# Expert layers on tokens sorted by their pair of experts, in 168 slots of 512 tokens instead of 256 dense passes

## The diff under test

The experts no longer run on all tokens. The 64 tiles are cut into two groups of 32 tiles (4096 tokens). In each layer each group is sorted by the pair of experts that its tokens use (six classes), so that a block of 512 sorted tokens holds mostly one class and needs two experts; where classes meet in a block, more are needed, and at most five such extra ones occur per group. So a group in a layer takes 8 x 2 + 5 = 21 slots of one expert on 512 tokens. The eight phases (4 layers x 2 groups) run in the order layer 0 group 0, layer 0 group 1, layer 1 group 0, and so on: 168 slots, written out without loops. In a phase the five extras come first, then 16 regular slots.

- Sorting: while a phase runs, DVE makes the next phase's classes, places and plan in its slots 4 to 8 (`route_offsets`, `route_shares`, `route_classes`, `route_places`, `route_needs`, `route_plan`), PE counts by two products (`count`), and POOL then writes all 32 tiles to their new places in DRAM (`d_rows`) by 32 indirect DMAs of 128 rows of 544 bytes each (`scatter`): 512 bytes of token, then shares, number, mean and deviation.
- Loads: SP loads the sorted group back into SBUF once per phase (`load_stage`, 2.23 MB), each block of 512 rows once more as the input of its slots (`load_rows`, 0.28 MB), and for each slot the weights of the expert that the plan names (`load_slot`, 0.92 MB in two DMAs), from a table `d_w` in DRAM into which all prepared weights are stored (`prepare`, `store_weights`). Four weight buffers (`WB`) and three row buffers are used.
- The products: `down` keeps the three fp32r products for f = 0, 1 (`SPLIT`), and takes one product in plain float32 for each of f = 2, 3, from `hf`, which ACT writes once; so the cast and half of the subtraction on DVE are gone.
- In an extra slot DVE reads the block's number from the plan into a register, and adds in two instructions of 512 elements.
- At the end the tokens go home by 64 indirect DMAs (`send_home`), and `finish` loads the experts' result from DRAM (`moe`, 0.26 MB per step of four tiles) where before it read `st.state`.
- `attention` starts with the load of the tokens alone, not of the first layer's weights too; before it, the semaphores of the earlier stages are cleared and all engines meet once.

The core of the diff (`+` lines of `experts` in the order of the file):

```diff
+GTILES = TILES // 2
+GBLOCKS = GTILES // CHUNK
+PAIRS = [(0, 1), (0, 2), (0, 3), (1, 3), (1, 2), (2, 3)]
+CLASSES = len(PAIRS)
+HOLDS = [(0, 1, 2), (0, 3, 4), (1, 4, 5), (2, 3, 5)]
+EXTRAS = CLASSES - 1
+GROUPS_OF = EXTRAS + GBLOCKS
+GSLOTS = EXTRAS + 2 * GBLOCKS
+NSLOTS = NPHASES * GSLOTS
+NBLOCKS = NPHASES * GROUPS_OF
...
-    hs = [sb(f"mo_h_{k}", [P, 2, FT, W], F32R) for k in ("high", "low")]
+    h = sb("mo_h", [P, SPLIT, W])
+    hf = sb("mo_h_whole", [P, 2, FT - SPLIT, W])
+    hs = [sb(f"mo_h_{k}", [P, 2, SPLIT, W], F32R) for k in ("high", "low")]
...
+    def block_of(s):
+        m, r = divmod(s, GSLOTS)
+        j = r if r < EXTRAS else EXTRAS + (r - EXTRAS) // 2
+        return m * GROUPS_OF + j, 0 if r < EXTRAS else (r - EXTRAS) % 2
...
+            def load_slot(s):
+                n, k = block_of(s)
+                m = phase(n)
+                g, l = m % 2, m // 2
+                col = 2 * GBLOCKS + n % GROUPS_OF if real(n) < 0 else k * GBLOCKS + real(n)
+                if s % GSLOTS == 0:
+                    sp.wait_ge(plan_ready, m + 1)
+                    for p in range(2):
+                        sp.wait_ge(w_out[p], 48 * (l + 1) * EXPERTS // 2)
+                wait(sp, yT_ready, s - WB + 1)
+                w = planned(g, col, EXPERTS - 1)
+                src = d_w[ds(w + l * EXPERTS, 1)].rearrange("o p n -> p (o n)")
+                sp.dma_start(wr[s % WB][:].bitcast(F32), src[:, 0:WPART]).then_inc(w_in[s % WB], 16)
+                sp.dma_start(wf[s % WB][:], src[:, WPART:WROW]).then_inc(w_in[s % WB], 16)
+            def load_rows(n):
+                m = phase(n)
+                g, b = m % 2, real(n)
+                wait(sp, xh_ready, n - 2)
+                if b < 0:
+                    b = planned(g, 2 * GBLOCKS + EXTRAS + n % GROUPS_OF, GBLOCKS - 1)
+                src = d_rows[ds(b * CHUNK + g * GTILES, CHUNK)]
+                sp.dma_start(row[n % 3][:], src.rearrange("t p c -> p t c")).then_inc(row_in[n % 3], 16)
+            def load_stage(m):
+                g = m % 2
+                sp.wait_ge(scattered, 16 * GTILES * (m + 1))
+                sp.dma_start(stage[g][:], d_rows[g * GTILES:(g + 1) * GTILES].rearrange("t p c -> p t c"))\
+                    .then_inc(stage_in[g], 16)
...
+            for s in range(NSLOTS):
+                n, k = block_of(s)
+                m, r = divmod(s, GSLOTS)
+                if r == 0:
+                    sp.wait_ge(plan_ready, m + 1)
+                    load_stage(m)
+                    load_rows(n)
+                    load_rows(n + 1)
+                if k == 0 and phase(n + 2) == m:
+                    load_rows(n + 2)
...
+            def scatter(q):
+                g = q % 2
+                pool.wait_ge(idx_ready, q + 1)
+                for t in range(GTILES):
+                    nc.gpsimd.indirect_dma_start(d_rows.rearrange("t p c -> (t p) c"),
+                                                 bass.IndirectOffsetOnAxis(idx[g][:, t:t + 1], 0),
+                                                 stage[g][:, t, :], None).then_inc(scattered, 16)
+            def send_home(m):
+                g = m % 2
+                pool.wait_ge(home_ready, g + 1)
+                for b in range(GBLOCKS):
+                    pool.wait_ge(y_taken, m * GSLOTS + EXTRAS + 2 * b + 2)
+                    for t in range(b * CHUNK, (b + 1) * CHUNK):
+                        nc.gpsimd.indirect_dma_start(d_y.rearrange("t p c -> (t p) c"),
+                                                     bass.IndirectOffsetOnAxis(home[g][:, t:t + 1], 0),
+                                                     stage[g][:, t, 0:C], None).then_inc(y_out, 16)
...
+                    bias = wf[s % WB][:, WTAIL + f:WTAIL + f + 1]
+                    if f < SPLIT:
+                        nc.scalar.activation(h[:, f, :], U[f], ACT.Gelu, bias=bias)
+                        nc.scalar.activation(hs[0][:, s % 2, f, :], U[f], ACT.Gelu, bias=bias).then_inc(h_ready, 1)
+                    else:
+                        nc.scalar.activation(hf[:, s % 2, f - SPLIT, :], U[f], ACT.Gelu, bias=bias).then_inc(h_ready, 1)
...
+                if b < 0:
+                    at = dve.value_load(plan[g][0:1, 2 * GBLOCKS + EXTRAS + n % GROUPS_OF:
+                                                2 * GBLOCKS + EXTRAS + n % GROUPS_OF + 1],
+                                        min_val=0, max_val=GBLOCKS - 1)
+                    nc.vector.tensor_tensor(z[:], Y.rearrange("p (t c) -> p t c", c=C), bcast(c[:, 0], C),
+                                            ALU.mult).then_inc(y_taken, 1)
+                    dve.wait_ge(y_taken, s + 1)
+                    home_of = stage[g][:, ds(at * CHUNK, CHUNK), 0:C]
+                    nc.vector.tensor_tensor(home_of, home_of, z[:], ALU.add).then_inc(extra_added, 1)
...
+            for s in range(NSLOTS + 4):
+                if s < NSLOTS:
+                    n, k = block_of(s)
+                    if k == 0 and n + 1 < NBLOCKS:
+                        turned_low(n + 1)
+                    if closes(s) and n + 2 < NBLOCKS:
+                        norm(n + 2)
+                if 0 <= s - 2 < NSLOTS:
+                    add(s - 2)
+                    f = ended(s, 2)
+                    if f is not None and routed(f):
+                        statistics(f)
+                if s < NSLOTS:
+                    low(s)
...
-                for f in range(FT):
-                    pe.wait_ge(h_low[f // HALF], EXPERTS * n + e + 1)
-                    high, low = (x[:, e % 2, f, :] for x in hs)
-                    nc.tensor.matmul(YT, w2[0][:, e, f, :], high, start=(f == 0), stop=False)
-                    nc.tensor.matmul(YT, w2[0][:, e, f, :], low, start=False, stop=False)
-                    last = nc.tensor.matmul(YT, w2[1][:, e, f, :], high, start=False, stop=(f == FT - 1))
+                for f in range(SPLIT):
+                    high, low = (x[:, s % 2, f, :] for x in hs)
+                    hi = w[:, 2 * FF + f * C:2 * FF + (f + 1) * C]
+                    lo = w[:, 2 * FF + (SPLIT + f) * C:2 * FF + (SPLIT + f + 1) * C]
+                    nc.tensor.matmul(YT, hi, high, start=(f == 0), stop=False)
+                    nc.tensor.matmul(YT, hi, low, start=False, stop=False)
+                    nc.tensor.matmul(YT, lo, high, start=False, stop=False)
+                for f in range(SPLIT, FT):
+                    pe.wait_ge(h_ready, FT * s + f + 1)
+                    last = nc.tensor.matmul(YT, wf[s % WB][:, (f - SPLIT) * C:(f - SPLIT + 1) * C],
+                                            hf[:, s % 2, f - SPLIT, :], start=False, stop=(f == FT - 1))
...
+            for s in range(NSLOTS + 4):
+                if s < NSLOTS:
+                    n, k = block_of(s)
+                    if k == 0 and n + 1 < NBLOCKS:
+                        if (f := ended(s, 4)) is not None and routed(f):
+                            pe.wait_ge(freshT_ready, fresh_count(f) + 1)
+                        turn(n + 1)
+                    up(s)
+                    if (w := prepare_at(s)) is not None:
+                        offsets(w)
+                if (f := ended(s, 3)) is not None and routed(f):
+                    if s < NSLOTS and k == 0 and n + 1 < NBLOCKS:
+                        pe.wait_ge(xhT_ready, n + 2)
+                    turn_fresh(f)
+                if 0 <= s - 2 < NSLOTS:
+                    back(s - 2)
+                if (f := logits_at(s)) is not None:
+                    route(f)
+                if s < NSLOTS and (q := route_at(s, 6)) is not None:
+                    count(q)
+                if 0 <= s - 1 < NSLOTS:
+                    down(s - 1)
...
+                sp.dma_start(moe[:, s], moe_dram[:, ds(g * CHUNK, CHUNK), :]).then_inc(o_in[s], 16)
...
+            nc.clear_and_free_semaphores(st.sems)
+            nc.all_engine_barrier()
```

902 lines of the change are left out of this document (537 added, 365 removed).

## The program it belongs to

```python
def _moe_layer(x, rw, rb, g, b, w1, b1, w2, b2):
    logits = jnp.einsum('bsh,he->bse', x, rw) + rb
    probs = jax.nn.softmax(logits, axis=-1)
    vals, idx = jax.lax.top_k(probs, K)                 # K = 2 of E = 4 experts
    vals = vals / vals.sum(axis=-1, keepdims=True)
    xhat = ...                                          # layer norm of x
    xe = xhat[None] * g[:, None, None, :] + b[:, None, None, :]
    h = jax.nn.gelu(jnp.einsum('ebsh,ehf->ebsf', xe, w1) + b1[:, None, None, :], approximate=False)
    y = jnp.einsum('ebsf,efh->ebsh', h, w2) + b2[:, None, None, :]
    expert_out = x[None] + y
    return jnp.einsum('bse,ebsh->bsh', comb, expert_out)   # comb: vals at idx, 0 elsewhere
```

## Where the time went without the edit

| | |
|---|---|
| median of 3 runs | 4617.27 us (4616.59 to 4617.51) |
| profiled execution | 4618.3 us, its span 4616.5 us |
| expert stage in it | from 2700.7 us to 4480.5 us |
| PE, DVE, ACT, POOL busy | 94%, 72%, 69%, 39% of the span |
| mean granted PE clock | 0.97 |

### Profiler output for the unedited kernel

How to read it: one execution, slowest core, us unless ns; L and a number is a source line. 1 busy time by engine, 2 the same in 40 slices (tenths; PEclk the granted TensorE clock), 3 DMA queues, 4 the chain that set the end, 5 groups by cost and what they waited for, 6 DMA issues and landing times. The chain is left out here.

```text
span 4616.5 us, 94772 instructions
## 1 busy us (share of the span) xinstructions
PE 4319.5 (94%) x28214; PEld 3308.5 (72%) x28214; DVE 3325.4 (72%) x7728; ACT 3201.3 (69%) x6955; POOL 1820.3 (39%) x2790
## 2 busy tenths in 40 slices
PE   3579999999999999999999969999999999999997
PEld 3457777777777777777777758887888788778877
DVE  6647777777777777777777757777777877787761
ACT  3457777777777777777777757676766677767752
POOL 1117776777767776777677730000000000000000
PEclk8679999999999999999999989999999999999999
DMA  4460000000000000000000000000000000000006
GB/s 120 121 189 24 20 23 21 24 18 24 21 22 23 20 23 21 24 19 23 22 22 23 20 26 0 0 0 19 0 0 0 19 0 0 0 1 0 0 30 190
DMA packets 205990, 132.93 MB, mean 29 GB/s; under 512 B 22257, under 2 KB 193121, under 8 KB 205921
## 3 DMA queue, kind: packets, MB, share of 16 engines
q1 hardware_dynamic: 196304, 129.79, 9.8%
q10 hardware_dynamic: 9616, 2.31, 0.3%
HBM read 80.41 MB, written 51.64 MB: 29 GB/s over the span
## 5 line engine op out<-in xcount | busy, mean ns | idle before, releaser
L1057 DVE TENSOR_REDUCE at_nmax<-psum 128x2 f32<-128x256 f32 (+1 forms) x1024 | 562.9, 550 | 514.4 <-PE psum L1321 514.4
L1319 PE MATMUL psum<-at_qk 128*128 128x256 f32 (+1 forms) x2048 | 913.0, 527 | 6.6 <-ACT at_prob L1169 0.3
L1178 ACT ACTIVATE at_high<-psum 128x256 f16<-128x256 f32 (+1 forms) x1024 | 513.1, 501 | 369.4 <-PE psum L1336 369.4
L1722 DVE TENSOR_TENSOR mo_h_low<-mo_h,mo_h_high 128x1024 fp32r<-128x1024 f32 x512 | 628.4, 1227 | 191.9 <-ACT mo_h_high L1632 181.9
L1169 ACT ACTIVATE at_prob<-psum,at_nmax 128x128 f32<-128x128 f32 (+1 forms) x2048 | 752.2, 427 | 1.7 <-DVE at_nmax L1057 1.6
L1630 ACT ACTIVATE mo_h<-psum,mo_bias 128x512 f32<-128x512 f32 x1024 | 682.4, 700 | 82.9 <-PE psum L1897 50.6
L1604 POOL TENSOR_TENSOR mo_fresh_mv<-mo_fresh_var,mo_minus_half 128x4 f32<-128x4 f32 x63 | 63.6, 1009 | 1558.1 <-DVE mo_fresh_var L1771 1558.0
L1065 DVE SCALAR_TENSOR_TENSOR at_low<-psum,at_high 128x256 f16<-128x256 f32 (+1 forms) x1024 | 567.5, 554 | 90.9 <-ACT at_high L1178 43.8
L1336 PEld LDWEIGHTS psum<-eye,at_prob 128*128 128x128 f32 x3072 | 367.6, 141 | 229.6 <-issue 126.9
L1336 PE MATMUL psum<-eye,at_prob 128*128 128x128 f32 x3072 | 502.8, 273 | 0.0
L1639 ACT ACTIVATE mo_yT<-psum,mo_b 128x512 f32<-128x512 f32 x256 | 176.8, 690 | 403.7 <-PE psum L1906 400.2
(11 more groups left out here) (241 smaller groups left out, 10131.8 us busy)
## 6 DMA issues: line engine op xcount, KB each, us to landing
d_o<-at_o SPq DMA_DIRECT2D x128, 128.0 KB, 1.9
fi_o<-d_o SPq DMA_DIRECT2D x16, 1024.0 KB, 5.9
d_vs<-se_vals SPq DMA_DIRECT2D x8, 1056.0 KB, 6.1
at_vsel<-d_vs SPq DMA_DIRECT2D x128, 66.0 KB, 1.8
at_qk<-d_kvT SPq DMA_DIRECT2D x64, 128.0 KB, 2.1
d_ks<-se_keysT SPq DMA_DIRECT2D x8, 768.0 KB, 6.4
at_ksel<-d_ks SPq DMA_DIRECT2D x128, 48.0 KB, 1.7
tk_x<-x SPq DMA_DIRECT2D x8, 512.0 KB, 5.4
```

Source lines behind the costliest of these rows:

```text
L1057: nc.vector.tensor_reduce(nmax[:, u, :], S[u % 2][:, 0:2 * unit_keys(u)].rearrange("p (a k) -> p a k", a=2), AX.X, ALU.max, negate=True).t ...
L1178: nc.scalar.activation(high[:, u % 2, 0:n], PT[u % 2][:, 0:n], ACT.Copy, scale=WEIGHT_SCALE).then_inc(high_ready, 1)
L1319: nc.tensor.matmul(out, qk[:, h, t * P:(t + 1) * P], qk[:, base:base + h + 2:h + 1, 0:n], start=True, stop=False)
L1722: nc.vector.tensor_tensor(hs[1][:, e % 2, tiles], h[:, tiles], hs[0][:, e % 2, tiles], ALU.subtract).then_inc(h_low[k], 1)
```

## Timing with the edit

Faster: a run takes 6.9% less time than it did.

The changed kernel takes 4301.46 us (median of 4 runs, 4298.21 to 4304.43); the kernel before took 4617.39 beside it (4 runs). The ratio is 0.9315, 95% interval 0.9299 to 0.9331: 316 us less, where 227 were forecast. The profiled execution took 4298.21 us.

The account below looks back on a forecast made before the run. PE was taken to bound the expert stage. Stage: 1286 + 25 + 108 + 97 + 18 = 1534 us for 1780, 246 less; with 13 back, 233, giving 4384, stated as 4390; range 4280 to 4580.

Parts of the forecast that it names:

- the likeliest case: Whole kernel: the prediction's terms hold, 4390 us, from 4310 to 4470; chance 58%.
- PE's own work: Expert stage's body without stalls: 168 slots of 6.68 us plus blocks' extra work and prepares, 1286 us.
- the 0.05 for the change of kind: In each slot: 0.05 us for PE changing between fp32r and float32 products.
- the balance of the kernel before: Old expert stage: 27.2 us per chunk, 24.6 of known products, 2.6 left for transposes, router's products and small waits.
- Boundaries: Between phases: PE waits 11.3 us for rows plus 2.4 for its clock, seven times, and 12 more: 108 us.
- Count in slot 6: PE's `count` waits 2.5 us for DVE's classes; with Exp's table loads 3.5 us per phase, seven phases: 25 us.
- X: POOL's time for one indirect DMA of 128 rows, taken as 1.5 us; hidden between phases up to 2.5.
- Rival four: POOL's scatters: above 2.5 us per list they delay every boundary; the gain is gone at 3.2 us; chance 11%.
- the second rival: Boundaries hidden, scatter time near its lower bound, start costs 65 us: about 4250 us; chance 12%.
- Rival three: Slots last longer than PE's work, 7.5 us instead of 6.7: 4520 us, 4470 to 4600; chance 17%.
- `finish`: Final stage: 0.26 MB more loaded per step makes its waits 1.3 us longer, eight times: 10 us.
- Tail: End of the expert stage: 10 us as before plus 8 for four scatters and their landing: 18 us.

Follow-up runs that it names:

- early rows: Changed kernel with prepares in odd slots, router's steps spread, next phase's rows issued one slot earlier, stage last, second semaphore in `finish`: 4118.90 us, ratio 0.8917.
- rows first: Changed kernel, but at a boundary SP issues the rows of the next phase's first two blocks ahead of the stage: 4246.58 us, ratio 0.9198.

## Afterwards

### Why the prediction was right, and where it was wrong

Faster, as forecast, and inside the range (4280 to 4580), but just below the likeliest case's own (4310 to 4470). The stage is 83 us shorter than the 1534 worked out. By terms:

**PE's own work was priced 100 us too high.** This is the step that failed. Forecast were 1286 us for the body without stalls; the kernel with early rows has next to no stalls left and needs 1185 us for all of it, twelve prepares and some 5 us of stall in its first two slots included. The parts are 168 slots at 6.34 us instead of 6.68 (57 us) and the regular block's extra work, 1.7 us (two slots of 8.0 and 6.4 less 12.7) instead of 2.6, on 48 blocks (43 us). In the slot, `back` was the larger error, 0.35 for 0.53, then float32, 0.86 for 0.94 each; the 0.05 for the change of kind has no row and none shows it now, and the six split products take 1.48, not 1.41. In the block, the fault is the balance of the kernel before: I divided 1000 us by their chunks, 27.2 us each, and put all that the known products left, 2.6 us, on every chunk. But an undisturbed chunk of the kernel before, from this row of it to the like one at 3515.95, is 26.5 us long:

```profile
3489.47 0.49 PE L1904 MATMUL psum<-mo_h_high,mo_w_high 128*128 128x512 f32 x1
```

The rest belongs to the ends of layers, where two chunks take 37 to 39 and 27 to 29 us, which the mean had spread over all chunks. The term for `up`, 2.81, was right to a hundredth.

**Slots 12 and 16 were not foreseen: 47 us lost** (six slots of some 16.6 us instead of 8.0, less the 0.8 us of products in each, which the prediction had counted). The prediction costed the prepares at PE's products alone, 11 us, and did not ask what stands behind DVE's read of the offsets in the count of `RT`. The kernel with prepares in odd slots gave 56 us back, boundaries included. Slot 9 was not foreseen either, 10 us. Two errors of opposite sign are why the total came close, and that it fell inside the range is luck: without these 57 us the kernel would be at some 4245 us, below 4280.

**Boundaries: right in mechanism, 21 us too high.** Forecast 108 us, measured 76.7 in slots 18 and 10.0 in slots 19 (against 7.2 us in phases 0, 2 and 4, where slot 19 holds a prepare, 6.4 in 1, 3 and 5, and 6.0 in 6), 87. The wait was put at 11.3 us, and 3.9 more in even phases; it is 9.2 to 9.8 and 11.5 to 12.0. I took the rate of the load of `state`, 238 GB/s; while PE waits at the seven boundaries it is 318 to 327. What the clock costs was near: 2.4 us forecast each time, and 87 us less the 73.0 of waiting leaves 2.0 each. That the rows come late because they stand behind the stage and the store is shown by the kernels with rows first and early rows. The Trainium skill, DMA: Bandwidth & Descriptors, Queues, rings and completion order, says that SP's transfers go through one ring on each DMA engine and that an engine takes them in the ring's order, though a later one may finish first. The trace agrees with that order: the stage, issued at 2933.96, landed 12.2 us later, at 2946.1, and DVE's wait for the rows ends at 2947.05.

**Count in slot 6: 25 forecast, 23 measured** (four slots at 4.0 more, three at 2.3). The wait is 2.0 us, the forecast had 2.5. This leaves out slot 9, above.

**The scatter: X is 1.26 us (32 lists in 40.4), I took 1.5.** POOL is busy 1.0 us per list and idle 0.3:

```profile
L1756 POOL DMA_INDIRECT d_rows<-stage,mo_idx x256 | 260.1, 1016 | 250.3 <-DVE mo_idx L2031 166.6 <-issue 83.7
```

The first scatter starts 27.6 us after the stage's start (28 forecast), the first `up` comes at 86.1 us (97 forecast; 8 of the 11 are X). Rival four's thresholds were tried by making X 2.5 and 3.8: at 3.8 its formula gives 36 x 2.5 + 224 x 1.3 = 381 us over the changed kernel, measured 377. So close a match is luck: the lists in the slots took 3.9 to 4.1 us, not 3.8, and the stalled slots of phases 0, 2 and 4 gave more slack than the formula has. Break even, interpolated between the two runs, lies at 3.5 us; I had 3.2, and the formula as written gives 3.26. The sum for the second rival, too, is off: 1286 + 25 + 20 + 65 + 18 leads to 4264 us, not to 4250. The Trainium skill, SBUF — State Buffer, SBUF: two separate sides, tells of a GpSimd DMA five times slower beside DVE's copy, 3100 for 620 ns. The traces don't show that size: the lists are 1.27 us apart at the start and 1.28 to 1.50 in the slots, where DVE is busy 63 to 74% of the time. But they show a blocking of that kind. A list that starts while DVE's subtraction (`mo_h_low`, 1.2 us) is running is recorded longer by what is left of it, less some 0.13 us:

```profile
4087.89 1.21 DVE L1890 TENSOR_TENSOR mo_h_low<-mo_h,mo_h_high 128x1024 fp32r<-128x1024 f32 x1
...
4088.26 1.68 POOL L1766 DMA_INDIRECT d_y<-stage,mo_home  x1 [7.58 <-DVE stage L1914]
```

The 94 lists that overlap a subtraction take 1.19 us in the mean and up to 1.93, the 62 that overlap no instruction of DVE 0.96, and lists that start before the subtraction don't grow. In all it is some 22 us over 320 lists, where it costs nothing.

**Rival three did not come.** Slots are as long as PE's work; DVE makes 40 register loads of some 0.3 us; at nine of them it idles, 12.9 us in all, for which the profile names no other cause, and PE doesn't wait there. It was near, though: with a subtraction half as large again (three products split), DVE does set slots 6 and 9.

**`finish`: 10 forecast, 10.0 measured**, in this profile; in those of the kernels that leave `finish` as it is it takes 143 to 147 us, 7 to 11 more than before. From one pair of steps to the next it is 17.2 us instead of 16.1. **Tail: 18 forecast, 22.2 measured.**

### What to carry to other kernels

- Price work from an undisturbed repetition in the trace, from row to row, not from a total divided by a count: the total holds what happens only at the ends of layers, 0.9 us per block and 43 us in all here. What repeats needs the closest look: 0.34 us too much in a slot that comes 168 times is 57 us.
- Where one PSUM bank serves several users in an order that one engine's reads count, ask of each user what that engine does before its read; moving the prepares by one slot was worth 1.3% here.
- In one DMA queue, what is needed first is issued first: a block's rows, 0.28 MB, behind 2.2 MB of stage cost 9 to 12 us at each of seven boundaries, and issued a slot ahead they cost nothing.
